# Two graph layers on one core: keys read as three spaced rows, picks made in PSUM, the last chunk cut at column 25

### Which function is being tuned?

```python
h = jnp.maximum(_layernorm(x), 0.0)
m = jax.nn.relu(h[src] + edge_attr_48)
x = x + (1.0 + eps[0]) * h + jax.ops.segment_sum(m, dst, num_segments=3125)
h = jnp.maximum(_layernorm(x), 0.0)
e = (h[dst] - h[src]) @ theta_w.T + theta_b + (h @ phi_w.T + phi_b)[src]
out = jax.ops.segment_max(e, dst, num_segments=3125)
return x + jnp.where(jnp.isneginf(out), 0.0, out)
```

### What was edited?

- The keys of a chunk lie in SBUF as 3 rows of 684 with a gap of 2 after each row, and the one-hot comparisons (VectorE) and distances (ScalarE) read them so; they write 2052 instead of 2048 contiguous values.
- A pick makes three predicated copies by the bits of z (candidate number 0 to 4), the first of double width, in place of a copy and four predicated copies. In layer 0 they happen in PSUM, and one add from there onto the edge attributes takes the place of the copy to `picked` and of its later add.
- TensorE's 16 columns are the first of each chunk, GpSimd's 15 the last ones.
- The last chunk is cut into 25 and 6 columns, before 23 and 8. The last six gathers have a semaphore of their own. `cum` and `end_i` of layer 0 are worked out ahead of the second part's scan.
- Loads of 127 rows go as 112 and 15 rows, the last output tile of 53 rows as 48 and 5.
- The comparison that makes `fixsel` and the memsets of `hT` move from GpSimd to VectorE, and `hT` lies in `attr[0]`. The six small loads of `edge_i` move from SyncE's queue to GpSimd's.

```diff
+    KROWS = 3
+    KROW = -(-Q * P // (2 * KROWS)) * 2
+    QW = KROWS * KROW
     assert A == Z * H and Z * D <= SLOT and 13 * (A - 1) >> 6 == H - 1
...
-    CUT = G + 2 * SUB
-    TB = T - CUT
+    TB = 6
+    CUT = T - TB
     FIRST = [(0, 3 * Z), (3 * Z, A)]
-    NODES = [(h * Z, (h + 1) * Z) for h in range(H - 1)] + [(A - Z, A - 2), (A - 2, A)]
+    NODES = [(h * Z, (h + 1) * Z) for h in range(H - 1)] + [(A - Z, A - 1), (A - 1, A)]
...
-        mask = sb("mask", [P, Z - 1, CHUNKS * Q], U8)
-        mine = [sb(f"mine{s}", [P, Z - 1, Q], U8) for s in range(2)]
+        mask = sb("mask", [P, 3, CHUNKS * Q], U8)
+        mine = [sb(f"mine{s}", [P, 3, Q], U8) for s in range(2)]
...
-        keyraw = [sb(f"keyraw{s}", [P, Q * P], F16) for s in range(2)]
-        gap = sb("gap", [P, Q * P], F16)
-        onehot = [sb(f"onehot{s}", [P, H, Q * P], F32R) for s in range(2)]
+        keyraw = [sb(f"keyraw{s}", [P, KROWS, KROW + 2], F16) for s in range(2)]
+        gap = sb("gap", [P, QW], F16)
+        onehot = [sb(f"onehot{s}", [P, H, QW], F32R) for s in range(2)]
         parts = sb("parts", [P, H, SPLITS, Z * D], F32R)
-        picked = sb("picked", [P, Q, D])
...
-        hT = [gat[g][0:65].rearrange("p t f -> p (t f)")[:, 0:Z * P] for g in range(2)]
-        assert Z * P <= G * D
+        hT = [attr[0][0:65].rearrange("p t f -> p (t f)")[:, g * Z * P:(g + 1) * Z * P] for g in range(2)]
+        assert 2 * Z * P <= T * D
...
-        src_pe = src_i[:].rearrange("p (k t) -> p k t", t=T)[:, :, G:T]
+        src_pe = src_i[:].rearrange("p (k t) -> p k t", t=T)[:, :, 0:Q]
+        def keys_of(s):
+            return keyraw[s][:, :, 0:KROW]
...
-                sp.dma_start(keyraw[s][:], key_d.ap()[bass.ds((k * T + G) * P, Q * P)].unsqueeze(0).to_broadcast([P, Q * P])
-                             ).then_inc(key_in[L][s], 16)
+                keys_k = key_d.ap()[bass.ds(k * T * P, QW)].rearrange("(r c) -> r c", r=KROWS)
+                sp.dma_start(keys_of(s), keys_k.unsqueeze(0).to_broadcast([P, KROWS, KROW])).then_inc(key_in[L][s], 16)
...
-                        sp.dma_start(flat[0:P - 1, left * D:T * D],
-                                     attr_head[:, (c * T + left) * D:(c + 1) * T * D]).then_inc(attr_in[s], 16)
+                        for p0, p1 in ((0, EVEN), (EVEN, P - 1)):
+                            sp.dma_start(flat[p0:p1, left * D:T * D],
+                                         attr_head[p0:p1, (c * T + left) * D:(c + 1) * T * D]).then_inc(attr_in[s], 16)
...
-                    sp.dma_start(out[(A - 1) * P:N, :], val[0:NT, A - 1, :]).then_inc(out_done, 16)
-            sp.wait_ge(out_done, 16 * (sum(a < A - 1 for a, _ in NODES) + 1))
+                    even = NT // 16 * 16
+                    for p0, p1 in ((0, even), (even, NT)):
+                        sp.dma_start(out[(A - 1) * P + p0:(A - 1) * P + p1, :], val[p0:p1, A - 1, :]).then_inc(out_done, 16)
...
-            def gather_chunk(L, i, s):
+            last_first = dst[(P - 1) * COLS:(P - 1) * COLS + 1].rearrange("(a b) -> a b", a=1)
+            pool.wait_ge(pads_set, 1)
+            with nc.allow_non_contiguous_dma(reason="one dst of each row"):
+                nc.gpsimd.dma_start(edge_i[0:P - 1, 0:1], dst_rows[:, 0:1]).then_inc(rims_in, 16)
+                nc.gpsimd.dma_start(edge_i[P - 1:P, 0:1], last_first).then_inc(rims_in, 16)
+                nc.gpsimd.dma_start(edge_i[1:P, 1:2], dst_rows[:, COLS - 1:COLS]).then_inc(rims_in, 16)
+                nc.gpsimd.dma_start(edge_i[0:P - 1, 2:3], dst_rows[:, COLS - 1:COLS]).then_inc(rims_in, 16)
+                nc.gpsimd.dma_start(edge_i[0:P - 2, 3:4], dst_rows[1:P - 1, 0:1]).then_inc(rims_in, 16)
+                nc.gpsimd.dma_start(edge_i[P - 2:P - 1, 3:4], last_first).then_inc(rims_in, 16)
+            def gather_chunk(L, i, s, last=False):
                 pool.wait_ge(idx_ready[L], 2 * i + s + 1)
                 pool.sem_inc(chunk_begun, 1)
-                to = gat[s] if L == 0 else attr[s]
+                to = gat[s][:] if L == 0 else attr[s][:, Q:T, :]
                 for t in range(G):
                     nc.gpsimd.indirect_dma_start(
                         out=to[:, t, :], out_offset=None, in_=table_d[L].ap(),
-                        in_offset=bass.IndirectOffsetOnAxis(ap=idx[s][:, t:t + 1], axis=0),
-                    ).then_inc(gathered[L][s], 16)
+                        in_offset=bass.IndirectOffsetOnAxis(ap=idx[s][:, Q + t:Q + t + 1], axis=0),
+                    ).then_inc(gathered_end[L] if last and t >= G - TB else gathered[L][s], 16)
...
-                step(nc.gpsimd.tensor_scalar(flag[:, 6:7], flag[:, 6:7], -1.0, None, ALU.add))
-                nc.gpsimd.tensor_scalar(fixsel[:], fixsel[:], flag[:, 6:7], None, ALU.is_equal).then_inc(seg_ready, 1)
+                nc.gpsimd.tensor_scalar(flag[:, 6:7], flag[:, 6:7], -1.0, None, ALU.add).then_inc(seg_ready, 1)
...
-                    pool.wait_ge(summed, CHUNKS + 1)
-                    for g in range(2):
-                        nc.gpsimd.memset(hT[g], 0.0).then_inc(hT_set, 1)
-                        pool.wait_ge(hT_set, 2 * g + 1)
-                        nc.gpsimd.memset(hT[g][64:65, :], 1.0).then_inc(hT_set, 1)
-                        pool.wait_ge(hT_set, 2 * g + 2)
...
-                nc.scalar.activation(gap[:], keyraw[s][:], ACT.Abs, bias=below[:, h:h + 1]).then_inc(gap_made, 1)
+                nc.scalar.activation(gap[:].rearrange("p (r c) -> p r c", r=KROWS), keys_of(s), ACT.Abs, bias=below[:, h:h + 1]
+                                     ).then_inc(gap_made, 1)
                 act.wait_ge(gap_made, n + 1)
...
-                    act.wait_ge(psum_read[1], NS * k + 2 + 2)
-                    act.wait_ge(gathered[1][s], 16 * G * (r + 1))
+                    act.wait_ge(psum_read[1], NS * (k + 1) + 2)
+                    act.wait_ge(gathered[1][s], 16 * (G * r + G - TB))
                 fill_msg(L, by_time(msg[:].rearrange("p f t -> p (f t)")[:, 0:D * (CUT + 1)], CUT + 1), s, 0, CUT)
+                if L == 0:
+                    count_row(k - 1, 1)
                 unpack(L, k + 1, s, r, by_time(state[1][:].rearrange("p f t -> p (f t)")[:, 0:D * (CUT + 1)], CUT + 1), 0, CUT)
                 if L == 0:
                     act.wait_ge(summed, k + 2)
                 else:
-                    act.wait_ge(psum_read[1], NS * (k + 1) + 2)
+                    act.wait_ge(gathered_end[1], 16 * TB)
                 fill_msg(L, by_time(msg_b, TB + 1), s, CUT, T)
-                if L == 0:
-                    count_row(k - 1, 1)
                 unpack(L, k + 2, s, r, state_b, CUT, T)
...
-                    nc.vector.tensor_scalar(onehot[s][:, h, :], keyraw[s][:], level[:, h:h + 1], None, ALU.is_equal
+                    nc.vector.tensor_scalar(onehot[s][:, h, :], keys_of(s), level[:, h:h + 1], None, ALU.is_equal
...
+            def attr_loads(k, r):
+                if not isinstance(k, int) or (k + 1) * T <= LAST:
+                    return r + 1
+                return r + (3 if LAST > k * T else 2)
+            def pick(L, k, s, j, r):
                 if j == 0:
                     dve.sem_clear(one_picked)
                     dve.wait_ge(mine_ready[L], k + 1)
-                    if L == 0 and after_first:
-                        dve.wait_ge(summed, k)
+                    if L == 0:
+                        dve.wait_ge(attr_in[s], 16 * attr_loads(k, r))
                     after[0] = 0
                 dve.wait_ge(groups_done[L], NS * k + j + 1)
+                dve.sem_inc(picks_begun, 1)
                 q0 = SUB * j
                 n = min(SUB, Q - q0)
-                to = picked[:, q0:q0 + n, :] if L == 0 else attr[s][:, G + q0:G + q0 + n, :]
-                nc.vector.tensor_copy(to, ps_gat[j % 2][:, 0:n, 0:D]).then_inc(one_picked, 1)
-                for z in range(1, Z):
+                ps, own = ps_gat[j % 2], attr[s][:, q0:q0 + n, :]
+                def choose(bit, to, a, b, width=1):
+                    return nc.vector.copy_predicated(
+                        to, mine[s][:, bit, q0:q0 + n].unsqueeze(2).to_broadcast([P, n, width * D]),
+                        ps[:, 0:n, a * D:b * D])
+                def done(ins):
                     after[0] += 1
+                    ins.then_inc(one_picked, 1)
                     dve.wait_ge(one_picked, after[0])
-                    nc.vector.copy_predicated(
-                        to, mine[s][:, z - 1, q0:q0 + n].unsqueeze(2).to_broadcast([P, n, D]),
-                        ps_gat[j % 2][:, 0:n, z * D:(z + 1) * D]
-                    ).then_inc(*((one_picked, 1) if z < Z - 1 else (psum_read[L], 1)))
-            def add_gathered(k, s, r):
-                two = isinstance(k, int) and 0 < LAST - k * T < T
-                dve.wait_ge(attr_in[s], 16 * (r + (2 if two else 1)))
-                dve.wait_ge(gathered[0][s], 16 * G * (r + 1))
-                theirs = attr[s][:, 0:G, :]
```

(177 more changed lines are left out.)

### What does the profiler show before the change?

One profiled execution on the slowest core, in us unless ns is written; L12 is line 12 of the kernel. 1 busy time (PEld: TensorE's weight loads), 2 busy tenths in 40 slices (PEclk: granted clock), 3 DMA queues, 4 the chain that ended last, 5 costly groups with the idle time before them and its releaser, 6 DMA issues. The chain is left out here.

```text
span 1242.7 us, 22798 instructions
## 1 busy us (share of the span) xinstructions
PE 1046.8 (84%) x8580; PEld 1022.6 (82%) x8580; DVE 864.4 (70%) x1525; ACT 848.0 (68%) x656; POOL 922.9 (74%) x860
## 2 busy tenths in 40 slices
PE   3989999999989899986469989898989999999940
PEld 3988899888988898885469889898989889989930
DVE  8778686877777686866646677676767677677642
ACT  4877778787867777774444777777777677777720
POOL 4777777777777777777547777777777777777735
PEclk9999999999999999998559999999999999999955
DMA  7234334343424343323121323232323232323212
GB/s 189 66 104 125 107 111 122 100 132 85 148 83 138 94 125 108 99 75 112 33 50 35 100 61 93 67 93 67 92 68 86 74 85 75 100 60 84 46 57 35
DMA packets 60245, 111.31 MB, mean 90 GB/s; under 512 B 29410, under 2 KB 43074, under 8 KB 60224
## 3 DMA queue, kind: packets, MB, share of 16 engines
q1 hardware_dynamic: 33664, 90.58, 20.9%
q0 software_dynamic: 26560, 20.45, 11.2%
HBM read 69.32 MB, written 41.65 MB: 89 GB/s over the span
## 5 line engine op out<-in xcount | busy, mean ns | idle before, releaser
L985 PE MATMUL banks<-parts,onehot 128*128 128x240 f32 x8320 | 1003.4, 283 | 105.7 <-DVE attr L774 42.7
L985 PEld LDWEIGHTS banks<-parts,onehot 128*128 128x128 f32 x8320 | 982.9, 195 | 121.5 <-DVE attr L774 47.3
L391 POOL DMA_INDIRECT gat<-table_d,idx x390 | 433.9, 1112 | 134.5 <-issue 134.5
L391 POOL DMA_INDIRECT attr<-table_d,idx x390 | 417.9, 1072 | 131.4 <-issue 117.3
L524 ACT ACTIVATE msg<-attr 128x1488 f32<-128x1488 f32 (+1 forms) x52 | 154.2, 2965 | 132.7 <-DMA attr<-table_d,idx 117.3
L477 ACT ACTIVATE gap<-keyraw,below 128x2048 f16<-128x2048 f16 x104 | 208.0, 2000 | 3.2 <-issue 0.8
L515 ACT COPY rows<-state 128x1488 f32<-128x1488 f32 (+1 forms) x52 | 152.5, 2932 | 74.8 <-DVE state L745 51.4
L735 DVE TENSOR_SCALAR onehot<-keyraw,level 128x2048 fp32r<-128x2048 f16 x156 | 201.6, 1293 | 0.2
L481 ACT ACTIVATE onehot<-gap 128x2048 fp32r<-128x2048 f16 x104 | 199.3, 1916 | 1.7
L745 DVE TENSOR_TENSOR_SCAN state<-banks,msg 128x1536 f32<-128x1536 f32 x50 | 167.8, 3356 | 1.7
L774 DVE COPY_PREDICATED picked<-mine,banks 128x192 f32<-128x192 uint8 x416 | 156.8, 377 | 14.3
(11 more groups left out here) (136 smaller groups left out, 266.7 us busy)
## 6 DMA issues: line engine op xcount, KB each, us to landing
scan_d<-rows SPq DMA_DIRECT2D x50, 744.0 KB, 3.3
keyraw<-key_d SPq DMA_DIRECT2D x52, 512.0 KB, 3.7
attr<-in_edge_attr_dram SPq DMA_DIRECT2D x24, 744.0 KB
gat<-table_d,idx POOLq DMA_INDIRECT x390
attr<-table_d,idx POOLq DMA_INDIRECT x390
scan_d<-rows SPq DMA_DIRECT2D x2, 552.0 KB, 2.7
val<-scan_d,end_i POOLq DMA_INDIRECT x50, 2.4
attr<-in_edge_attr_dram SPq DMA_DIRECT2D x1, 738.2 KB
```

The lines of the kernel that those rows point to most:

```text
L391: nc.gpsimd.indirect_dma_start(out=to[:, t, :], out_offset=None, in_=table_d[L].ap(), in_offset=bass.IndirectOffsetOnAxis(ap=idx[s][:, t:t ...
L985: last_one = nc.tensor.matmul(ps_gat[j % 2][:, o, 0:Z * D], onehot[s][:, h, q * P:(q + 1) * P], parts[:, h, n, :], start=(h == 0 and o % 2 ...
```

### What were the times without the change?

| | before |
|---|---|
| median of 3 runs | 1242.59 us (1239.75 to 1246.02) |
| the profiled execution's own time, and its span | 1244.56 us, 1242.7 us |
| mean granted TensorE clock | 0.926 |
| TensorE busy | 1046.8 us (84%), 8580 matmuls |
| GpSimd busy | 922.9 us (74%) |
| VectorE busy | 864.4 us (70%) |
| ScalarE busy | 848.0 us (68%) |
| 390 gathers of layer 0 / of layer 1 | 433.9 us / 417.9 us busy |

### Did it help?

New time over old: 0.9017, so faster.

The changed kernel took 1121.62 us (median of 4 runs, 1121.2 to 1122.69), the kernel before 1243.09 us (median of 4 runs, 1239.75 to 1246.02): a ratio of 0.9017, 95% interval 0.8995 to 0.9039. That is 121 us less, where 70 us less was forecast.

A forecast was written before the change was run, and what follows sets the result against it. The prediction took GpSimd's gathers to bound the kernel, with TensorE next. From 1242.6 us it took 35 (layer 1), 22 (layer 0), 9 (end of layer 0) and 4 (last cut, output): about 1173 us, range 1145 to 1210.

The forecast's parts named there:

- What bounds the kernel: Within a layer GpSimd's gathers hold the kernel: 15 undisturbed ones need 18.6 us, layer 1 takes 21.1 us per chunk.
- What frees them: The one-hot comparison over three spaced rows slows from 1.42 to some 2.2 us and stops delaying gathers, about 1.9 us per chunk.
- The next limit: TensorE, about 19 us for its matmuls, paces chunks at about 19.3 us in layer 1, 20 in layer 0; saves 35 and 22 us.
- both ends of the step: Layer 0 was expected at 20 us per chunk, saving some 22 us over 26 chunks.
- VectorE's room: VectorE pays 3 x 0.85 us more per chunk, regains 0.6 to 1.5 us, stays at 17 to 18.5 us.
- The fear of a slower kernel: Longer comparisons delay the picks, VectorE paces both layers at about 22 us per chunk, ending near 1285 us; slower 0.06.
- The ends: End of layer 0, without the add's load wait and GpSimd's comparison, saves 9 us; later cut and split output about 4 us.

### Why was the prediction wrong?

The main cause of the measured gain is one property of the keys' layout: with an odd number of rows VectorE's one-hot comparison no longer delays GpSimd's gathers, which set the pace of both layers. Setting the rows of the changed kernel to 4 or 2 gave 1240.1 and 1239.9 us, setting them to 5 gave 1120.3, and 3 is the change itself at 1121.6. The comparison took 1.31 us with even numbers and 2.34 us with odd ones. Put alone into the kernel before, the three rows gave 1150.4 us, 92 of the 121 us. The slower instruction made the faster kernel. The odd numbers also go with 2052 and 2050 written values in place of 2048, so the runs show the layout as the cause and do not part these two traits of it.

Step by step:

- **What bounds the kernel: right.** The gathers were said to hold it. The mean gather of layer 1 fell from 1072 to 944 ns, and the time from its first to its last gather from 535.5 to 485.7 us. The gathers' own durations shrank by 49.7 us, so all of it came from them; in layer 0 it is 55.1 us on both counts.
- **What frees them: right, a little off in price.** The comparison was expected to go to 2.2 us and to stop delaying gathers. It went to 2.34 us. Before, 75 of layer 1's 390 gathers, three of 15 in a chunk, took over 1 us (1.61 us on average); after, none did. The Trainium skill (VectorE: DVE Perf Modes, "What auto-detection actually checks") lets a one-source operation in SBUF use both of VectorE's read ports if the outermost dimensions of source and destination are both even or equal. The traces agree: 3 against 2052 and 5 against 2050 took 2.34 us, 2 and 4 against 2048 took 1.31 us. The Trainium skill (SBUF — State Buffer, "SBUF: two separate sides") says that such an operation keeps GpSimd off the shared ports for its whole length. With 4 rows a gather that began 0.09 us behind a comparison of 1.28 us took 2.00 us instead of 0.94, which agrees.
- **The next limit: wrong, and this is the step that failed.** TensorE was said to take over at about 19.3 us per chunk in layer 1 and 20 in layer 0, for a saving of 35 and 22 us. It did not. The gathers still set the pace: layer 1 ran at 485.7/26 = 18.7 us per chunk, which is 15 undisturbed gathers of 0.94 + 0.30 us, and layer 0 at 496.4/26 = 19.1, 15 of 0.97 + 0.30 us. The saving was 49.8 and 55.1 us.
- **In layer 1 the reason was the clock.** The forecast added TensorE's half-speed stretches of before to its 18.35 us of work, as if they belonged to the load. They went away. Before, TensorE stood still for 0.7 to 2.8 us ahead of most chunks. Behind some of these pauses the granted clock fell to 0.50, the lower of its two levels (1.2 of 2.4 GHz), and the chunk's 160 matmuls took 19.9 us instead of 18.4. Two chunks before and then one after show it (timeline of TensorE: start, duration, and the pause ahead of it in brackets):

```profile
932.25 19.91 PE L985 MATMUL banks<-parts,onehot 128*128 128x240 f32 x160 [2.40 <-DVE attr L774]
953.09 18.40 PE L985 MATMUL banks<-parts,onehot 128*128 128x240 f32 x160 [0.93 <-DVE attr L774]
```

```profile
693.12 18.45 PE L1039 MATMUL banks<-parts,onehot 128*128 128x240 f32 x160 [0.17 <-ACT onehot L495]
```

- The chunk shown of the kernel after takes TensorE 18.45 + 0.17 us, just under the gathers' 18.7. So the two are nearly level, and faster gathers alone would gain little more. Past layer 1's start the clock stays at 1.00 in every 20 us window of it. Two neighbouring windows of each kernel (the columns are window, length, busy us of PE, PEld, DVE, ACT and POOL, then clock, DMA share and GB/s), before and then after:

```profile
920.00:940.00 20.00, 17.60 (x142) 17.41 (x141) 12.57 (x23) 14.78 (x9) 15.50 (x15) 0.91 0.32 83
940.00:960.00 20.00, 19.07 (x169) 18.88 (x168) 15.17 (x28) 14.39 (x10) 15.64 (x15) 1.00 0.31 82
```

```profile
640.00:660.00 20.00, 20.00 (x180) 20.00 (x179) 18.26 (x25) 16.18 (x10) 15.13 (x17) 1.00 0.35 97
660.00:680.00 20.00, 19.92 (x178) 19.73 (x177) 17.52 (x23) 16.66 (x13) 15.13 (x17) 1.00 0.32 84
```

- In the version with 4 rows the pauses and the dips are back together (clock 0.96 to 0.98 over 240 us windows), with the same TensorE program. That they go together is shown. That the pause causes the dip was not tried by itself, and a long pause is not enough: in layer 1 before, from 690 us on, all nine dips came behind pauses of 1.7 us or more, but five pauses of 2.2 to 2.7 us had none behind them. The changed kernel's one dip within layer 0 (0.50 at 62 to 64 us) came behind a pause of 2.02 us. The Trainium skill (TensorE: Matmul & The Clock Gate, "What's actually happening") says that the clock follows TensorE's recent activity. These rows agree.
- **In layer 0 both ends of the step were off.** The forecast started from about 21 us per chunk and expected 20, which it did not work out. The layer had been paced at 551.5/26 = 21.2 us. There 95 of 390 gathers took over 1 us, in all 65 us too long, or 2.5 us per chunk, more than three delayed gathers of 0.6 us. After, 19 are left, 11 us too long in all, or 0.4 us per chunk: 16 of them beside layer 0's own add. A forecast could have taken the rate from the first and last gather, and the floor from 15 undisturbed ones plus what that add still costs.
- **VectorE's room: right.** Its work was put at 17 to 18.5 us per chunk. In layer 0 it is busy for 181.16 of 200 us, 17.3 us per chunk of 19.1, and in layer 1 for 193.18 of 220 us, 16.4 of 18.7. The rows alone, with the old picks, kept it busy for 193.52 of 200 us, gave 506.9 us for layer 0's gathers instead of 496.4, and 1150.4 us in all. This is where the shorter picks seem to pay, though they were not tried by themselves. The fear of a slower kernel, with VectorE as the pacer at 22 us per chunk, did not come true even without them.
- **The ends: right in kind, small by 5 us.** Expected were 9 and 4 us, measured 12.9 us from layer to layer and 4.8 us at the end. Putting the 127-row loads back in one piece cost 16 us, since the last chunk's first pick then waits 17.03 us; putting the comparison that makes `fixsel` back on GpSimd cost 4 us. These are prices in the changed kernel, whose picks need the load earlier: before, only the add waited for it, for 8.28 us, and ran beside that comparison. So they don't add up to the 12.9 us. What the later cut and the split output are worth by themselves was not tried.

With 4 rows of keys and all the rest of the change, the kernel took 1240.1 us, 0.2% less than before (interval 0.9956 to 1.0005). The profile shows 12 us less between the layers and 5 us less at the end, but layer 1's gathers took 9.5 us more than before the change, and the profiled execution's span of 1233.4 us lay at the low end of that kernel's times. As many of layer 1's gathers were long as before, 75, but each was longer, 1.73 against 1.61 us on average. With 2 rows they took 11 us more. Why they meet the comparisons at worse moments there was not settled.

### What carries over to other kernels?

Where GpSimd issues the transfers that set the pace, look in the timeline for issues that take longer than the shortest, and at what VectorE runs beside them; a VectorE operation that is off the critical path may be worth slowing if that stops it from blocking. When a bound is lifted, take the next one from the undisturbed rate of each engine: stretches of reduced clock beside pauses may go when the pauses go. A load over 127 of the 128 partitions is worth a look: here 738 KB in 127 rows, issued at 547.6 us, was waited for until 581.3 us, and split into 112 and 15 rows the larger part, 651 KB, landed in 4.5 us. Other numbers of rows were not tried.

### What did the runs show of the hardware?

- A copy of 48 values per partition on VectorE, 0.21 us by itself, was held for 6.92 us until a GpSimd comparison of 8.43 us over 3200 values ended; the scan after it ran at its usual 2.76 us. The same comparison takes 1.88 us on VectorE.
- The add of layer 0, with both inputs in SBUF, delays a gather too. After the change a chunk has at most this one long gather, and 16 of layer 0's 26 chunks have it:

```profile
309.81 0.91 DVE L818 TENSOR_TENSOR attr<-attr,gat 128x720 f32<-128x720 f32 x1 [0.56 <-DMA gat<-table_d,idx]
309.93 1.61 POOL L411 DMA_INDIRECT gat<-table_d,idx  x1 [0.30 <-issue]
```
